# Scan stage: six buffers for broadcast B and C, reordered loads, and the out projection moved into the FFN's accumulators

### Which function is being tuned?

```python
# Mamba, D_INNER = 1024, D_STATE = 16; dt, x (xt), B, C, gate come from projections
def step(state, inp):
    dt_t, x_t, B_t, C_t = inp
    state = state * jnp.exp(dt_t[..., None] * A) + dt_t[..., None] * B_t[:, None, :] * x_t[..., None]
    return state, jnp.einsum('bds,bs->bd', state, C_t)
y = (ys.transpose(1, 0, 2) + xt * D) * silu(gate)
mamba = jnp.einsum('bld,ed->ble', y, out_proj_w)
# ternary FFN, 512 -> 2048 -> 512
ffn = jnp.einsum('bse,de->bsd', silu(xn @ wu.T) * (xn @ wg.T), wd)
x = x + mamba + ffn
```

### Which lines change?

`bc` gets six buffers used in turn: groups 0 and 1 of the next chunk are loaded at steps 40 and 56 of this one, groups 2 and 3 at its steps 119 and 123. The second tile's `dt` and `u` are loaded ahead of `xt`, the FFN's inputs and weights; the next chunk's `xc` is loaded at step 112 (before: step 2 of the next chunk); `x_io` is first loaded at step 24. The FFN's slices run from step 16 to 112. The out projection's matmuls are spread: those of row tiles 0 and 1 for m = 0 to 2, and of row tiles 2 and 3 for m = 0 to 6, add to the FFN's open accumulators; m = 3 to 6 of row tiles 0 and 1 come at steps 123 to 125, and the four of m = 7 at steps 8 to 12 of the next chunk. The number of matmuls and of additions to `x_io` (8 a chunk) stays, `yg` has 8 buffers instead of 9, and the gate comes one step later in its tile (7, before 6).

```diff
-    FFN_AT = STEPS - SUBS * FT * PER_F
+    FFN_AT = 16
     SLICES = NC * SUBS * FT
     DOWN_LAG = 2
-    PROJECT_AT, PER_T = 8, 6
-    OUTS, YGS, HS = 12, KI + 1, 3
+    GATE_AT = 7
+    OUTS, HS, BCS = 12, 3, SG + 2
...
-    add_at = {}
+    add_at, project_at = {}, {}
+
+    def project_later(step, n, t, m):
+        project_at.setdefault(step, []).append((n, t, m))
+
+    WITH_FFN = (3, 3, KI - 1, KI - 1)
     for n in range(NC):
-        for sub in range(SUBS):
-            last = slot((n * SUBS + sub + 1) * FT - 1) + PER_F * DOWN_LAG + 2
-            for j in range(2):
-                add_at[last + 1 + j] = (n, 2 * sub + j)
-    project_at, xp_at = {}, {}
-    for n in range(NC):
-        for t in range(TPC):
-            first = (n + 1) * STEPS + PROJECT_AT + PER_T * t
-            for m in range(KI):
-                project_at.setdefault(first + m * PER_T // KI, []).append((n, t, m))
-            xp_at[first + PER_T + 1] = (n, t)
+        first = n * STEPS
+        closed = [slot((n * SUBS + sub + 1) * FT - 1) + PER_F * DOWN_LAG + 2 for sub in range(SUBS)]
+        for t in (0, 1):
+            for m in range(WITH_FFN[t]):
+                project_later(first + TILE * (m + 1) + GATE_AT + 3 + 3 * t, n, t, m)
+            add_at[closed[0] + 1 + t] = (n, t, 0)
+        for t in (2, 3):
+            for m in range(WITH_FFN[t]):
+                ready = TILE * (m + 1) + GATE_AT
+                project_later(first + max(ready + t - 1, closed[0] - first + 8 + 4 * m + 2 * (t - 2)), n, t, m)
+            add_at[closed[1] + 2 + t] = (n, t, 0)
+        for t in (0, 1):
+            for m in range(WITH_FFN[t], KI):
+                project_later(closed[1] + 5 + m // 2 if m < KI - 1 else first + STEPS + GATE_AT + 1, n, t, m)
+            add_at[first + STEPS + GATE_AT + 2 + t] = (n, t, 1)
+        for t in (2, 3):
+            project_later(first + STEPS + GATE_AT + 1 + t, n, t, KI - 1)
+            add_at[first + STEPS + GATE_AT + 2 + t] = (n, t, 1)
...
-        bc = sb("bc", [P, SG, 2, CH], F32)
+        bc = sb("bc", [P, BCS, 2, CH], F32)
-        yg = sb("yg", [P, YGS, CH], F32)
+        yg = sb("yg", [P, KI, CH], F32)
...
+                turn = n * SG + g
+                if turn >= BCS:
+                    last = (turn - BCS) // SG * STEPS + (KI - 1) * TILE + CG * ((turn - BCS) % SG + 1)
+                    wait(sp, out_done, vector_outs[last])
+                    wait(sp, pool_out_done, pool_outs[last])
                 for w in range(2):
                     row = w * DS + SPS * g
-                    sp.dma_start(bc[:, g, w, :], bc_d[row:row + SPS, n * CH:(n + 1) * CH].unsqueeze(1).broadcast_to(
-                        [SPS, CPS, CH])).then_inc(bc_loaded[g], 16)
+                    sp.dma_start(bc[:, turn % BCS, w, :], bc_d[row:row + SPS, n * CH:(n + 1) * CH].unsqueeze(1).broadcast_to(
+                        [SPS, CPS, CH])).then_inc(bc_loaded[turn % BCS], 16)
...
             def store_x(n):
-                sp.wait_ge(y_added, TPC * (n + 1))
+                sp.wait_ge(added, 2 * TPC * (n + 1))
...
             load_du(0)
-            load_states(0, 0)
-            for g in range(1, SG):
+            for g in range(SG):
                 load_states(0, g)
+            load_du(1)
             load_xs(0)
             load_xc(0)
             for F in range(3):
                 load_ug(F)
             load_down(0)
-            load_x(0)
             for Q in range(ALL):
...
-                if s == 2 and tile + 1 < NC * KI:
+                if s == 2 and 0 < tile < NC * KI - 1:
                     wait(sp, decay_done, TILE * tile)
                     wait(sp, inp_done, SG * tile)
                     load_du(tile + 1)
                 if s == 7 and tile + 1 < NC * KI:
                     wait(sp, yg_done, tile)
                     load_xs(tile + 1)
-                if n and q == 2:
-                    load_xc(n)
-                if n and q == FFN_AT + 4:
+                if q == FFN_AT + PER_F * SUBS * FT and n + 1 < NC:
+                    load_xc(n + 1)
+                if n and q == FFN_AT:
                     store_x(n - 1)
-                if n and q == FFN_AT + 10:
+                if q == FFN_AT + 8:
                     load_x(n)
-                if q == STEPS - 2 and n + 1 < NC:
-                    for g in range(SG - 1):
-                        last = n * STEPS + (KI - 1) * TILE + CG * (g + 1)
-                        wait(sp, out_done, vector_outs[last])
-                        wait(sp, pool_out_done, pool_outs[last])
-                        load_states(n + 1, g)
-                if q == 4 and n:
-                    wait(sp, out_done, vector_outs[n * STEPS])
-                    wait(sp, pool_out_done, pool_outs[n * STEPS])
-                    load_states(n, SG - 1)
+                if n + 1 < NC and q in (2 * TILE + 8, 3 * TILE + 8, STEPS - 9, STEPS - 5):
+                    load_states(n + 1, (2 * TILE + 8, 3 * TILE + 8, STEPS - 9, STEPS - 5).index(q))
...
-                    wait(pe, ffn_added, n * TPC + 2 * sub)
-                    wait(pe, y_added, n * TPC)
+                    wait(pe, added, 2 * TPC * n + 2 * sub)
...
-                                              stop=(f == FT - 1 and part == LO))
+                                              stop=(f == FT - 1 and part == LO and sub == 0))
...
             def project(n, t, m):
-                if m == 0:
-                    pe.wait_ge(ffn_added, (n + 1) * TPC)
-                    wait(pe, y_added, n * TPC + t - 1)
-                if t == 0:
-                    pe.wait_ge(yg_done, n * KI + m + 1)
-                mm = nc.tensor.matmul(f_ps[:, t % 2, :], yg[:, (n * KI + m) % YGS, P * t:P * (t + 1)], out_w[:, m, :],
-                                      start=(m == 0), stop=(m == KI - 1))
-                if m == KI - 1:
+                pe.wait_ge(yg_done, n * KI + m + 1)
+                if m == WITH_FFN[t]:
+                    pe.wait_ge(added, 2 * TPC * n + TPC + max(t - 1, 0))
+                mm = nc.tensor.matmul(f_ps[:, t % 2, :], yg[:, m, P * t:P * (t + 1)], out_w[:, m, :],
+                                      start=(m == WITH_FFN[t]), stop=(m == KI - 1 or (t >= 2 and m == WITH_FFN[t] - 1)))
+                if m == KI - 1 or (t >= 2 and m == WITH_FFN[t] - 1):
                     mm.then_inc(projected, 1)
...
-                if tile >= YGS:
-                    wait(dve, projected, (tile - YGS) // KI * TPC + TPC)
-                nc.vector.tensor_tensor(yg[:, tile % YGS], y_ps[:, :], sgb[:, d % 2], ALU.mult).then_inc(yg_done, 1)
-
-            def add_ffn(n, t):
-                dve.wait_ge(d_ready, (n * SUBS + t // 2 + 1) * FT)
-                dve.wait_ge(x_loaded, 16 * (n + 1))
-                nc.vector.tensor_tensor(x_io[:, t], f_ps[:, t % 2, :], x_io[:, t], ALU.add).then_inc(ffn_added, 1)
-
-            def add_y(n, t):
-                dve.wait_ge(projected, n * TPC + t + 1)
-                dve.wait_ge(ffn_added, n * TPC + t + 1)
-                nc.vector.tensor_tensor(x_io[:, t], f_ps[:, t % 2, :], x_io[:, t], ALU.add).then_inc(y_added, 1)
+                wait(dve, projected, 6 * n)
+                nc.vector.tensor_tensor(yg[:, d], y_ps[:, :], sgb[:, d % 2], ALU.mult).then_inc(yg_done, 1)
+
+            def add(n, t, turn):
+                if turn == 0 and t < 2:
+                    dve.wait_ge(d_ready, (n * SUBS + 1) * FT)
+                    dve.wait_ge(x_loaded, 16 * (n + 1))
+                else:
+                    dve.wait_ge(projected, 6 * n + (t - 1 if turn == 0 else t + 3))
+                if turn:
+                    dve.wait_ge(added, 2 * TPC * n + t + 1)
+                nc.vector.tensor_tensor(x_io[:, t], f_ps[:, t % 2, :], x_io[:, t], ALU.add).then_inc(added, 1)
...
-                if Q >= TILE and Q % TILE == CG * (SUM_LAG - 1) + 2 and Q // TILE <= NC * KI:
+                if Q >= TILE and Q % TILE == GATE_AT and Q // TILE <= NC * KI:
                     gate_y(Q // TILE - 1)
                 if Q in add_at:
-                    add_ffn(*add_at[Q])
-                if Q in xp_at:
-                    add_y(*xp_at[Q])
+                    add(*add_at[Q])
```

More of the change, by code:

```diff
@@ L1666, in scan_ffn_phase @@
         consts_loaded, tables_done = sem("consts_loaded"), sem("tables_done")
-        bc_loaded = [sem(f"bc_loaded{s}") for s in range(SG)]
+        bc_loaded = [sem(f"bc_loaded{s}") for s in range(BCS)]
         du_loaded, xs_loaded = ([sem(f"{n}{b}") for b in range(2)] for n in ("du_loaded", "xs_loaded"))
@@ L1671, in scan_ffn_phase @@
         (decay_done, inp_done, scan_done, carried, out_done, pool_out_done, out_used, yg_done, projected, ug_ready,
-         th_done, up_done, h_done, h_hi_done, h_lo_done, d_ready, ffn_added, y_added) = (sem(n) for n in (
+         th_done, up_done, h_done, h_hi_done, h_lo_done, d_ready, added) = (sem(n) for n in (
              "decay_done", "inp_done", "scan_done", "carried", "out_done", "pool_out_done", "out_used", "yg_done",
```

(17 more changed lines are left out.)

### Where does the old version spend its time?

The page is one execution under the profiler, slowest core; times in us unless marked ns, Lnnn a source line. Parts: engine busy times, 40 slices in busy tenths (PEclk is TensorE's granted clock), DMA queues, the critical chain, the costliest instruction groups (busy, mean ns, idle before and its releaser), DMA issues. The chain is left out here.

```text
span 3226.7 us, 41363 instructions
## 1 busy us (share of the span) xinstructions
PE 2337.4 (72%) x13163; PEld 1646.2 (51%) x13163; DVE 2204.1 (68%) x2818; ACT 1261.2 (39%) x2046; POOL 1692.7 (52%) x1001
## 2 busy tenths in 40 slices
PE   6197999995999999954328677037757766775777
PEld 6085444444999899842216555015524433552444
DVE  4746577773566666546645666469969987997995
ACT  1011344443555555522216555334424433442442
POOL 0002750003877777757601222468857866885883
PEclk9998899997999999976658888559979987997899
DMA  5378274545888888868742222477766776785781
GB/s 213 125 277 239 52 168 120 154 111 167 274 267 277 267 265 273 262 217 262 240 167 105 108 96 104 145 178 204 210 155 196 203 188 158 216 223 137 208 222 54
DMA packets 323464, 605.75 MB, mean 188 GB/s; under 512 B 33360, under 2 KB 132960, under 8 KB 316688
## 3 DMA queue, kind: packets, MB, share of 16 engines
q1 hardware_dynamic: 292816, 533.61, 55.0%
q0 software_dynamic: 24672, 67.27, 7.1%
q10 hardware_dynamic: 5856, 3.41, 0.5%
HBM read 469.44 MB, written 134.61 MB: 187 GB/s over the span
## 5 line engine op out<-in xcount | busy, mean ns | idle before, releaser
L1829 POOL TENSOR_TENSOR scan_inp<-scan_ub,scan_bc 128x2048 f32<-128x2048 f32 x128 | 582.8, 4553 | 284.4 <-DMA scan_bc<-m_bc 129.3
L1807 ACT ACTIVATE scan_decay<-scan_dtb,scan_a 128x512 f32<-128x512 f32 x512 | 351.8, 688 | 313.0 <-DVE scan_state L1943 222.2
L1860 PE MATMUL scan_ug_ps<-scan_xc,scan_tern_ug 128*128 128x256 f32 x2048 | 316.4, 315 | 181.8 <-DVE scan_h L1963 181.7
L1860 PEld LDWEIGHTS scan_ug_ps<-scan_xc,scan_tern_ug 128*128 128x128 f32 x2048 | 292.9, 219 | 239.9 <-issue 239.1
L931 POOL TENSOR_TENSOR moe_gu_lo<-moe_gu_in,moe_gu_hi 128x2048 fp32r<-128x2048 f32 x64 | 295.9, 4624 | 63.9 <-ACT moe_gu_hi L1012 63.5
L1943 DVE TENSOR_TENSOR_SCAN scan_state<-scan_decay,scan_inp 128x512 f32<-128x512 f32 x192 | 229.9, 1220 | 76.5 <-issue 42.9
L1943 DVE TENSOR_TENSOR_SCAN scan_state<-scan_decay,scan_carry,scan_inp 128x512 f32<-128x512 f32 x192 | 241.6, 1281 | 57.3 <-issue 36.2
L692 ACT ACTIVATE att_probs<-att_st_ps 128x1024 f32<-128x1024 f32 (+1 forms) x192 | 154.8, 810 | 294.9 <-PE att_st_ps L616 199.8
L1955 DVE TENSOR_TENSOR scan_out<-scan_state,scan_bc 128x512 f32<-128x512 f32 x384 | 257.9, 672 | 4.6 <-ACT scan_carry L1785 3.5
L921 POOL COPY moe_index<-moe_tokens_of 128x2 uint32 (+1 forms) x64 | 72.2, 1128 | 303.2 <-DVE moe_tokens_of L1040 303.2
L719 DVE TENSOR_REDUCE att_top<-att_s_ps 128x1 f32<-128x512 f32 (+3 forms) x256 | 147.8, 589 | 121.3 <-PE att_s_ps L597 65.4
(11 more groups left out here) (238 smaller groups left out, 5562.7 us busy)
## 6 DMA issues: line engine op xcount, KB each, us to landing
scan_tern_ug<-tern SPq DMA_DIRECT2D x128, 512.0 KB, 4.9
moe_gu_in<-in_w_gate SPq DMA_DIRECT2D x64, 512.0 KB, 6.8
moe_gu_in<-in_w_up SPq DMA_DIRECT2D x64, 512.0 KB, 8.0
moe_d_in<-in_w_down SPq DMA_DIRECT2D x64, 512.0 KB, 3.8
y_rows<-moe_y SPq DMA_DIRECT2D x64, 512.0 KB, 5.3
scan_dtb<-m_dt SPq DMA_DIRECT2D x128, 256.0 KB, 5.8
scan_ub<-m_u SPq DMA_DIRECT2D x128, 256.0 KB, 8.9
scan_tern_down<-tern SPq DMA_DIRECT2D x128, 256.0 KB, 4.1
```

The source lines that it names most:

```text
L1807: nc.scalar.activation(decay[:, Q % 2], dtb[:, d % 2, j], ACT.Exp, scale=a_sb[:, CG * d + j, g:g + 1]).then_inc(decay_done, 1)
L1829: nc.gpsimd.tensor_tensor(inp[:, k % 2], ub[:, d % 2], bc[:, g, 0, :].unsqueeze(1).broadcast_to([P, CG, CH]), ALU.mult).then_inc(inp_done, 1)
L1860: mm = nc.tensor.matmul(ug_ps[:, which], tern_ug[:, F % 4, which, P * k:P * (k + 1)], xc[:, part, k, SUB * sub:SUB * (sub + 1)], start=(k ...
```

### How long did it take before?

| | us |
|---|---|
| median of 3 runs | 3217.45 |
| profiled execution | 3228.59 |
| its span | 3226.7 |
| first load of the scan stage issued | 2060.78 |
| first scan / last product with C | 2089.88 / 3187.09 |

### Faster or slower?

Run time went down by 3.2%.

The changed kernel takes 3102.35 us (median of 4 runs, 3092.34 to 3104.71); the kernel before, run beside it, 3209.82 us (4 runs, 3196.20 to 3227.91). The medians are 107 us apart; the ratio is 0.9676 (95% interval 0.9636 to 0.9715), 3.2% faster.

A forecast was written before the change was run, and what follows sets the result against it. The prediction took VectorE, 95% busy inside a chunk, to bound the scan stage, with only its idle time to gain: 68 + 17 + 26 - 7 = 104 us, from 3217 to 3113 us, 3090 to 3150 in 8 of 10 cases.

The forecast's parts named there:

- the gain at the second tile: Chunk 0's second tile: with its `dt` load moved ahead, 17 us of VectorE's 22.7 us wait come back.
- the price of the new waits: Scan stage: projection matmuls among the FFN's, VectorE's adds at steps 121 and 9, loads near step 115 cost 7 us.
- The chunk boundaries: Three chunk boundaries: spare buffers and earlier B and C loads bring back 68 of 75 us of VectorE's waits.
- The tail behind the last scan step: From last gate to store: of 32 matmuls and their adds four each stay, about 4 us; 26 us back.
- The rival: Each of 128 FFN slices delayed 0.9 us, VectorE waits: 115 us lost, 3221 us; no own chance, within 1% had 0.04.

### Why was the prediction right in its time and wrong in two of its terms?

The forecast was 3113 us, 104 us less than before; 3102.35 was measured, and the scan stage became 102.6 us shorter (1165.9 us before, 1063.3 after, one profiled execution each). Two of its terms failed, the gain at the second tile and the price of the new waits: together they were some 19 us too good. That the sum came out within 2 us all the same is luck. The chunk boundaries gave 7 us more than forecast, and some 12 us came from waits that the prediction did not name.

**The main cause is the one it named: VectorE's waits for broadcast B and C at the three chunk boundaries, 75.1 us before, 0.2 after.** It expected 68 us back, and 75 came. With six buffers for B and C alone put into the old kernel (and one FFN buffer single to make room) these waits were 1.1 us and the kernel took 3141.8 us, 0.977 of the kernel before. So the spare buffers suffice. But the prediction gave them as the only reason, and the rest of the change takes most of the same waits away too. With four buffers, and B and C loaded where they were before, the changed kernel took 3130.6 us and the waits were 27.9 us, not 75. Two reasons show. A chunk's FFN now ends at its step 112 of 128, so its weight loads no longer hold up SyncE's queue ahead of B and C, and the wait for the first group (18.1 us before) is gone; this is read from the traces, as no run moved the FFN alone. And `xc`'s 2 MB no longer stand in front of the fourth group: with `xc` too put back behind the boundary, still with four buffers, the stage was 21 us longer. Some 11 us of the difference stay unexplained. Half of the old wait was also the slowness of the load itself: cut into one-row DMAs in the old kernel, the fourth group was in use 17.2 us behind its issue instead of 29.1, the boundary waits fell to 37.7 us and the time to 3166.4 us (the kernel before beside it: 3199.6).

**The second tile: 17 us expected, some 8 came.** This step failed. The prediction took it that the second tile's `dt` and `u`, moved to the front of the queue, land in time and cost nobody else anything. VectorE's 22.7 us wait for them shrank to 3.9, but waits for a free product buffer grew by 10.4 us: TensorE's first sum, which waits for `xt` and its gate, now behind those loads, began only 31.6 us after the first scan, and all 12 product buffers were full. With `dt` and `u` put back behind the others the stage was 11.5 us longer. With `xt` put in front of them the 9.2 us wait went, but the second tile's waits grew to 9.6 us and a 3.7 us wait for a carry came in, so the stage stayed as long (1064.4 us). In the 70 us from the first scan on the DMA engines are 95% busy (226 GB/s), and these two orders, `dt` and `u` first or `xt` first, only moved the wait from one tile's data to the other's.

**The tail behind the last scan step: 26 us expected, 25.7 came** (last gate to last store 30.5 us, then 4.8).

**The new waits: 7 us expected, 17.6 came.** This is the second term that failed. The prediction named VectorE's additions that wait for out projection sums, and took 7 us for them and all other new waits. The additions at step 121 of each chunk and at step 9 of the next wait 1.9 to 3.3 us each, seven times; the last matmul that each waits for was placed only one step ahead of it, and TensorE runs it behind the sums of the scan's products. With the additions two steps later these waits vanished and the stage was 18.1 us shorter (one execution, 3086.1 us for the kernel). The rival, that the FFN's 128 slices are each delayed by 0.9 us, did not happen: no wait of VectorE for the FFN's products shows after the change.

**Not foreseen:** the gate, one step later in its tile, hardly waits for TensorE any more (9.6 us before; after 2.1, all in the tail), and waits for carries, decays and the last FFN sums fell by about 4 us. No run tried the gate's step alone. The sum from the traces is 75 + 8 + 26 - 18 + 8 + 4 = 103 us.

### What carries over to other kernels?

A wait at a boundary is a race between when a load may be issued and how long it takes to land: read the issue time, the landing time and what the in-order queue does in between. Here six buffers alone took 74 of the 75 us, one-row loads alone 37, and the rest of the change without the spare buffers 47, so their gains do not add. When a fix moves one load forward in a stretch where the DMA engines are full, look for the buffer ring that fills because something else came late. Where an in-order engine adds up another engine's result, leave it some steps of slack: one step cost 2 to 3 us each time here, and three, as tried, cost nothing.

### What did the runs show of the hardware?

- A DMA that spreads 4 rows of 2 KB over 128 partitions (256 KB written) took 3.06 us of the queue's issue time, eight of them in a row 24.46 us, or 86 GB/s by issue time; the same bytes as 32 DMAs of one row onto 32 partitions took 15.23 us:

```profile
2065.15 24.46 SPq L1690 DMA_DIRECT2D scan_bc<-m_bc  x8
```

```profile
2058.01 15.23 SPq L1691 DMA_DIRECT2D scan_bc<-m_bc  x32
```

  The Trainium skill, "DMA: Bandwidth & Descriptors", section "Why a DMA increments its semaphore by 16 and not by 1", says that a DMA runs on the largest number of engines up to 16 that divides the slowest dimension of both sides; by that rule, as an estimate, the 4-row load would use 4 engines and the one-row load 16. The traces agree: while 4-row loads were all but alone, the 16 DMA engines were 26% busy at 99 GB/s, as 4 full engines would be, and from issue to use the one-row loads were faster (17.2 us against 29.1). The start of the stage became only 1.5 us shorter; there the one-row loads shared engines that were full (1.06, 275 GB/s) with a 2 MB load of another queue.
- `xc`'s loads of 1 MB landed in 4.8 us (median of four) in the changed kernel and in 19.2 us in the kernel before, where they were issued between B/C loads. With the B/C loads cut into rows and `xc` in its old place it was 12.6 us, so about half of the difference goes with the form of the B/C loads; the rest came with the new places of the loads. Issue, KB each, median us to landing: before, with one-row loads, and after:

```profile
scan_xc<-xnT_hi SPq DMA_DIRECT2D x4, 1024.0 KB, 19.2
```

```profile
scan_xc<-xnT_hi SPq DMA_DIRECT2D x4, 1024.0 KB, 12.6
```

```profile
scan_xc<-xnT_hi SPq DMA_DIRECT2D x4, 1024.0 KB, 4.8
```

- The unchanged part ahead of the scan stage took 2034.9 to 2063.8 us in the nine profiled executions, which is more than most of the differences studied here.
